# Attention block on eight cores: a store order, an operand in PSUM, a split of maxima and a residual are moved

**Trace summary.** One profiled execution on the slowest core, in us unless ns is written; L12 is line 12 of the kernel. 1 busy time (PEld: TensorE's weight loads), 2 busy tenths in 40 slices (PEclk: granted clock), 3 DMA queues, 4 the chain that ended last, 5 costly groups with the idle time before them and its releaser, 6 DMA issues.

```text
span 102.6 us, 3047 instructions; the slowest of 8 cores (95.4 to 102.6 us)
## 1 busy us (share of the span) xinstructions
PE 91.0 (89%) x1294; PEld 47.4 (46%) x1294; DVE 66.5 (65%) x133; ACT 60.9 (59%) x114; POOL 16.3 (16%) x37
## 2 busy tenths in 40 slices
PE   5866999999998749999999999998799999999760
PEld 2215222465844114654464643454356556657340
DVE  4975699889899933646859999999970200033641
ACT  5065755776320024764463388978899899993620
POOL 7940064063030520000003000300011000000000
PEclk9999999999999995555599999999999999999999
DMA  0799964952532321132000000000000000000002
GB/s 19 195 264 320 237 108 143 252 163 66 159 108 84 125 70 40 36 114 91 0 0 0 11 0 6 0 11 0 0 6 0 11 6 0 6 0 0 0 18 84
DMA packets 7210, 7.06 MB, mean 69 GB/s; under 512 B 1362, under 2 KB 5650, under 8 KB 7198
## 3 DMA queue, kind: packets, MB, share of 16 engines
q1 hardware_dynamic: 7198, 6.88, 23.9%
HBM read 4.80 MB, written 2.03 MB: 67 GB/s over the span
## 4 chain that ended last, share of the span: by engine, by line
PE 56%; DMA 15%; ACT 10%; SPq 8%; DVE 6%; issue 2%; DVEq 0%; ACTq 0%
PE ps L739 18%; PE ps L712 13%; PE ps L676 7%; ACT pr L961 5%; DMA q_scr<-qparts 4%; DMA xk<-in_x_keys 4%; DMA k_scr<-kparts 3%; DMA q<-rows_out 3%; SPq L439 3%; SPq L433 3%; PE ps L720 3%; PE ps L786 2%; PE ps L564 2%; PE ps L686 2%; PE ps L748 2%
## 5 line engine op out<-in xcount | busy, mean ns | idle before, releaser
L1098 DVE TENSOR_REDUCE negm<-ps 128x2 f32<-128x1024 f32 (+7 forms) x60 | 44.1, 793 | 10.3 <-PE ps L686 5.7
L961 ACT ACTIVATE pr<-ps 128x512 f32<-128x512 f32 (+1 forms) x58 | 37.7, 708 | 17.8 <-PE ps L720 17.1
L676 PE MATMUL ps<-kb,q 64*64 64x512 bf16 (+7 forms) x192 | 23.3, 365 | 0.0
L712 PE MATMUL ps<-q,kb 51*64 51x512 bf16 (+15 forms) x256 | 19.6, 316 | 3.3 <-DMA q<-rows_out 2.1
L739 PE MATMUL ps<-pr,vpad 128*32 128x256 f32 (+3 forms) x384 | 21.5, 342 | 0.2 <-ACT oraw L951 0.2
L712 PEld LDWEIGHTS ps<-q,kb 51*64 51x64 bf16 (+1 forms) x256 | 8.1, 114 | 11.9 <-issue 5.3
L739 PEld LDWEIGHTS ps<-pr,vpad 128*32 128x32 f32 x384 | 9.3, 111 | 6.8 <-issue 3.0
L676 PEld LDWEIGHTS ps<-kb,q 64*64 64x64 bf16 (+1 forms) x192 | 8.4, 113 | 6.4 <-issue 3.3
L720 PE MATMUL ps<-mq,mk 64*64 64x128 bf16 (+1 forms) x144 | 11.1, 224 | 0.0
L1111 DVE RECIPROCAL rden<-ps 128x16 f32<-128x16 f32 (+1 forms) x5 | 1.2, 238 | 14.7 <-PE ps L748 12.5
L686 PE MATMUL ps<-mk,mq 64*64 64x128 bf16 x128 | 10.7, 234 | 0.0
(11 more groups left out here) (92 smaller groups left out, 91.5 us busy)
## 6 DMA issues: line engine op xcount, KB each, us to landing
kb<-k_scr SPq DMA_DIRECT2D x12, 96.0 KB
rope<-in_rope SPq DMA_DIRECT2D x2, 512.0 KB, 7.1
k_scr<-kparts SPq DMA_DIRECT2D x2, 288.0 KB, 4.5
q<-q_scr SPq DMA_DIRECT2D x6, 96.0 KB
xk<-in_x_keys SPq DMA_DIRECT2D x2, 256.0 KB, 3.8
late<-in_late SPq DMA_DIRECT2D x1, 384.0 KB, 4.4
k_scr<-kparts SPq DMA_DIRECT2D x2, 192.0 KB, 3.0
q_scr<-qparts SPq DMA_DIRECT2D x1, 288.0 KB, 3.2
```

The lines of the kernel that those rows point to most:

```text
L676: mm = pe.matmul(ps[j * QB:(j + 1) * QB, b, at % BANK:at % BANK + n], q[HALF_AT[r], 2 * g + j, x * QB:(x + 1) * QB], kb[HALF_AT[r], c // H ...
L712: mm = pe.matmul(ps[keys, bank, col:col + (TILES - kt) * QB], kb[at, kt // HT, 2 * g + j, k0:k0 + QB], q[at, 2 * g + j, kt * QB:], start=( ...
L961: act.activation(pr[:, at:at + len(banks), :], ps[:, bank:bank + len(banks), :], ACT.Exp, scale=SCALE).then_inc(s_read, len(banks))
L1098: ins = dve.tensor_reduce(most, scores, AX_X, ALU.max, negate=True)
```

**Old kernel.**

| What | Value |
|---|---|
| device time, median of 3 (lowest, highest) | 106.61 us (104.13, 106.86) |
| profiled execution: its own time | 104.35 us |
| its span, slowest core (all cores) | 102.6 us (95.4 to 102.6) |
| busy: TensorE, VectorE, ScalarE, GpSimd | 91.0, 66.5, 60.9, 16.3 us |
| TensorE waits for the DMA `q<-rows_out` | 2.1 us, once |
| next longest waits of TensorE | 1.2 us (`warm`), 1.2 us (`pr`, in four), 1.1 us (`xn`) |

**Reference program.**

```python
# x: (4, 1024, 128) float32, 16 heads of 8
def attention(x, qkv_w, qkv_b, out_w, out_b):
    q, k, v = split_heads(x @ qkv_w + qkv_b)
    q, k = rotary(q), rotary(k)              # x1*cos - x2*sin, x1*sin + x2*cos
    scores = causal(q @ k.T * 8 ** -0.5)
    return merge_heads(softmax(scores) @ v) @ out_w + out_b
x = x + attention(layernorm(x), ...)
x = x + real(ifft(fft(layernorm(x)) @ w_complex)) + ffn_bias
```

**Change tried.** It has four parts. (1) The six DMAs of group 2 that stood ahead of the first row DMAs in SyncE's order are put behind them: queries and the first key half behind the rows of set (0, 0), the second key half behind those of set (0, 1). (2) The first rotary product of queries and of keys is written back into its PSUM bank, and the sum reads it from there; TensorE waits for the sums where it waited for the reads, one key projection stands ahead of two selections, and ScalarE takes the second half of the query rows ahead of the first key parts. (3) The last group's maxima are joined earlier and cut by VectorE instead of GpSimd. (4) The residual matmuls of the first half come behind the turn of the attention.

```diff
+JOIN_AFTER = SET_END[:HG - 1] + [[max(n for n, u in enumerate(UNITS[HG - 1]) if any(p[2] > 0 for p in u))]]
 # SyncE
             load_k(1, 1)
-            load_q(2)
-            load_k(2, 0)
             for g, n in SETS:
                 rows_to_q(g, n)
                 if (g, n) == (0, 0):
+                    load_q(2)
+                    load_k(2, 0)
+                if (g, n) == (0, 1):
                     load_k(2, 1)
-                if (g, n) == (0, 1):
                     load_q(3)
                     load_k(3, 0)
                     load_k(3, 1)
 # GpSimd
-            for g, n in SETS:
+            for g, n in SETS[:-1]:
                 cut_max(g, n)
 # TensorE
             project_k(1, 0)
             select_k(0, 1)
-            pe.wait_ge(q_read, 2)
+            pe.wait_ge(q_rotated, 2)
             select_q(0, 0)
             select_k(0, 2)
+            project_k(1, 1)
             select_q(0, 1)
             select_q(0, 2)
-            project_k(1, 1)
...
                         if n == 1:
-                            pe.wait_ge(k_read, 4)
+                            pe.wait_ge(k_rotated, 4)
...
+            turn_attention(0)
             residual(0)
-            turn_attention(0)
             turn_last(1)
 # ScalarE
             q_rows_out(0)
+            q_rows_out(1)
             for n in range(len(PIECES)):
                 first_part(1, n)
-            q_rows_out(1)
 # VectorE
-                    dve.scalar_tensor_tensor(out=kprod[:, half, j], in0=ps[:, K_BANK[half][j], :],
+                    turned = ps[:, K_BANK[half][j], :]
+                    dve.scalar_tensor_tensor(out=kprod[:, half, 1] if j else turned, in0=turned,
...
-                    dve.tensor_tensor(kprod[:, half, 0, c], kprod[:, half, 0, c], kprod[:, half, 1, c], ALU.add)
+                    dve.tensor_tensor(kprod[:, half, 0, c], ps[:, K_BANK[half][0], c], kprod[:, half, 1, c], ALU.add)
 # (the same for qprod, with Q_BANK)
...
-                    if SET_END[g][i] == u and (g, i) in JOINED_AT:
+                    if JOIN_AFTER[g][i] == u and (g, i) in JOINED_AT:
...
+            def last_cut(u):
+                g = HG - 1
+                dve.wait_ge(joined, JOINED_AT[g, 0] + 1)
+                dve.wait_ge(ring_read, RING_AT["max", g, u] + 1)
+                cut = [mcut[:, g, :, a, :] for a in range(PARTS)]
+                most = negm[:, g, 0, :, :]
+                own(dve.tensor_copy(cut[0], most))
+                dve.tensor_tensor(mrest[:, g, :, :], most, cut[0], ALU.subtract)
+                own(dve.tensor_tensor(cut[1], most, cut[0], ALU.subtract))
+                dve.tensor_tensor(cut[2], mrest[:, g, :, :], cut[1], ALU.subtract).then_inc(mcut_done, 1)
...
+                if (what, g, n) == ("max", HG - 1, SET_END[HG - 1][0]):
+                    last_cut(n)
```

More of the change, by code:

```diff
@@ L1059, in rotary_k @@
                 for c in PIECES:
-                    dve.tensor_tensor(kprod[:, half, 0, c], kprod[:, half, 0, c], kprod[:, half, 1, c], ALU.add).then_inc(k_rotated, 1)
+                    dve.tensor_tensor(kprod[:, half, 0, c], ps[:, K_BANK[half][0], c], kprod[:, half, 1, c], ALU.add).then_inc(k_rotated, 1)
             def rotary_q(j):
                 dve.wait_ge(q_projected, j + 1)
-                return dve.scalar_tensor_tensor(out=qprod[:, j].rearrange("p (t c) -> p t c", t=TILES),
+                out = qprod[:, 1] if j else ps[:, Q_BANK[0], :]
+                return dve.scalar_tensor_tensor(out=out.rearrange("p (t c) -> p t c", t=TILES),
                                                 in0=ps[:, Q_BANK[j], :].rearrange("p (t c) -> p t c", t=TILES),
@@ L1076, in _ @@
             for c in PIECES:
-                dve.tensor_tensor(qprod[:, 0, c], qprod[:, 0, c], qprod[:, 1, c], ALU.add).then_inc(q_rotated, 1)
+                dve.tensor_tensor(qprod[:, 0, c], ps[:, Q_BANK[0], c], qprod[:, 1, c], ALU.add).then_inc(q_rotated, 1)
             for n, c in enumerate(PIECES):
```

**Estimate beforehand.** TensorE, busy almost throughout, was taken to bound the kernel, with the slowest core setting the time. 96.9 us at full clock less 2.1 and 0.4, plus 1.75 outside the span, gave 96.2; timed-run loss made it 97.5, range 95.2 to 102.5.

**Effect.** Faster: a run takes 8.2% less time than it did.

| | before | after |
|---|---|---|
| device time, median (lowest, highest) | 105.62 us (104.13, 106.86), 4 runs | 95.75 us (95.62, 96.27), 4 runs |
| ratio | | 0.918, 95% interval 0.911 to 0.925 |
| spans of the 8 cores in the profile | 95.4 to 102.6 us | 93.2 to 94.1 us |
| lowest mean clock of a core | 0.923 | 0.988 |

What follows compares the result with a forecast made beforehand.

Steps and rivals of the forecast that it cites:

- The wait: At TensorE's longest wait, for the first rows: issuing their DMA at about 31.5 us removes the whole 2.1 us.
- The clock: Behind the wait for the first rows: without it no core falls to the lower clock, worth up to 5.7 us.
- The sum: Slowest core at full clock, 96.9 us, less 2.1, less 0.4, is 94.4; with 1.75 between span and device time 96.2.
- The amount added for timed runs: From the 96.2 us sum to 97.5: some loss in timed runs, above all where a core's clock still falls.
- The rotary sums: Queries' rotary sums on VectorE: 0.85 us goes if GpSimd's work slowed them and PSUM avoids it; 0.3 counted.
- The cut of the last maxima: Last maxima cut by VectorE: worth 0 to 0.3 us, since TensorE had other work then.
- The moved residual: At the turned attention: gives nothing, as ScalarE is at its output copy from 92.34 to 92.70 us.
- Group 2's later loads: Group 2's DMAs behind the rows: issued some 3 to 6 us later, their data wanted only behind 50 us.
- The strongest way to slower: Later loads and changed order open another idle stretch of some 2 us, the clock falls again: 109 us; slower 0.03.

**Why the prediction was right, and where its sizes were off.**

**The main cause.** The DMA that brings the first row maxima (the rows) had been issued behind four others that nobody wanted yet, the loads of group 2; TensorE sat idle for it for 1.1 to 2.3 us on every core, and in the profiled execution its clock on two of eight cores then was at half speed (1.2 GHz) for some 13 us. (The description of the change counts six DMAs ahead of the rows; four stood ahead of the first rows, two between the first and the second.) The time is that of the slowest core, so the whole kernel paid. With the wait filled by idle matmuls and nothing else changed, the kernel took 99.28 us against 107.15 for the kernel before on that chip: 7.9 us are the clock. With the DMAs reordered and nothing else changed it took 97.12: the other 2.2 us are the wait itself and what the idle matmuls took beyond it (on core 1 TensorE came to the rows 0.6 us later than before). With everything but the reordering it took 106.60, not told apart from the kernel before. The rows were ready at 31.42 us on core 1 of the kernel before and their DMA was issued at 34.20; between the two SyncE issued group 2's queries and keys:

```profile
31.22 1.45 SPq L439 DMA_DIRECT2D q<-q_scr  x2
...
32.71 1.45 SPq L433 DMA_DIRECT2D kb<-k_scr  x2
```

**The wait.** It was forecast that an earlier DMA would take away the whole wait of 2.1 us, the rows arriving at 34.6 us where TensorE comes at 35.2. That held: the DMA was issued at 31.14 us instead of 34.20, and TensorE started on the rows at 34.84 without waiting. It was not issued as the copy ended (30.48), since SyncE was still issuing group 1's keys, but there was slack for that.

**The clock.** It was forecast that without the idle stretch no core would fall to the lower clock, worth up to 5.7 us, the difference between two cores of one execution. The mechanism held: no core of the kernel after has a mean clock under 0.987 in any of its four runs, and the spans in the profile are 93.2 to 94.1 us. The size was too small for the timed runs, where the clock was worth 7.9 us: in the 13 executions of the kernel before that ran beside the experiments, three to six cores fell, and the slowest core had a mean clock down to 0.903 where that of the profiled execution has 0.933. A mean of 0.903 over 105.4 us would be some 20 us at half speed instead of 13, by estimate; why some cores stayed down longer, or whether they fell twice, is open. The filled wait shows that the idle stretch is the cause and does not merely go with the fall: with the rows' DMA issued about as late (34.05 us against 34.20), matmuls in the idle stretch alone kept the clock up. In the kernel before, core 1's stretches around the wait read:

```profile
34.00:38.00 4.00, 1.88 (x20) 1.00 0.30 93
38.00:42.00 4.00, 4.00 (x44) 0.51 0.11 38
42.00:46.00 4.00, 4.00 (x53) 0.50 0.30 92
46.00:50.00 4.00, 4.00 (x49) 0.50 0.18 62
```

and in the kernel after:

```profile
34.00:38.00 4.00, 4.00 (x66) 1.00 0.33 101
38.00:42.00 4.00, 4.00 (x83) 1.00 0.22 64
42.00:46.00 4.00, 4.00 (x92) 1.00 0.35 114
46.00:50.00 4.00, 4.00 (x88) 1.00 0.11 34
```

(busy time and matmuls, granted clock, DMA share, GB/s). TensorE is busy in both from 38 us on; only the number of matmuls tells that less work is done at half the clock, 146 against 263 in these 12 us.

**The sum.** The forecast took the span of core 4, 96.9 us, as that of the slowest core at the full clock, and took the wait of 2.1 us off it. But 2.1 us is the wait of core 1. Core 4's waits in the kernel before read:

```profile
PE ps L564 <- DVE kprod L1055: 1.6, 1, 1.6
PE ps L712 <- DMA q<-rows_out: 1.4, 1, 1.4
```

Its wait for the rows was 1.4 us, and it had lost another 1.6 us at the start, waiting for VectorE's first rotary product, where the kernel after loses 0.2. Its span fell by 3.3 us to 93.6. So the forecast of 94.4 us for the slowest span (94.1 measured) is close in part by luck. Core 3 shows the terms better: its clock held, its wait was 2.3 us, and its span fell from 96.7 to 93.5 us, by the wait and 0.9 us more.

**The amount added for timed runs.** The sum of the terms was 96.2 us, and 1.3 us were added, to 97.5, for cores whose clock might still fall. This step was mis-sized: no core had a mean clock under 0.987 in any of the four runs, and they took 95.62 to 96.27 us. The plain sum was within 0.5 us of the median of 95.75, with the luck just told.

**The rotary sums.** 0.85 us less on VectorE was forecast for the queries' two rotary sums with one operand in PSUM, if GpSimd's work was what slowed them, with 0.3 of it reaching the end. The sums fell from 1.61 to 0.75 us, and with both operands back in SBUF the kernel took 96.87 us against 96.59: 0.3 at the median, with overlapping ranges, so the size is not settled. The second part as a whole, this operand with a key projection and the second half of the query rows moved ahead, brought more: put onto the reordered DMAs, it took the kernel from 97.12 us to 96.54 (three executions of 96.19 to 96.86 and one of 98.60 with a core's mean clock at 0.977). The rest beyond the 0.3 would be the moved work, to which the forecast gave no term; no run shows it by itself. That GpSimd's work beside them was the reason is what the traces point to: two SBUF operands take 1.60 us beside its work and 0.76 without. In the Trainium skill, GPSIMD Engine Reference lists (section Specifications) that GpSimd shares its SBUF interfaces with VectorE, with contention where a VectorE instruction has two SBUF inputs; the trace agrees.

**The cut of the last maxima.** 0 to 0.3 us was forecast for cutting them on VectorE instead of GpSimd, and nothing is seen of it. The kernel without this part and without the moved residual took 96.54 us, the kernel after 96.59 on the same chip. The timeline of core 1 after shows why:

```profile
66.33 1.23 DVE L1103 TENSOR_REDUCE negm<-ps 128x2 f32<-128x1024 f32 x1 [0.44 <-PE ps L688]
...
68.16 0.17 DVE L1123 TENSOR_TENSOR mcut<-mrest,mcut 128x16 bf16<-128x16 f32 x1
...
68.17 1.07 PE L741 MATMUL ps<-pr,vpad 128*32 128x256 f32 x16
...
69.17 0.24 PE L699 MATMUL ps<-identb,mcut 128*48 128x128 bf16 x1
```

The cut ends at 68.33, 0.77 us behind the last reduction (67.56); on GpSimd it ended 1.32 us behind it (77.48 against 76.16). But TensorE has sixteen value matmuls in its queue ahead of the turn, and turns at 69.17, 1.61 us behind the reduction in both kernels.

**The moved residual.** Nothing was forecast from putting the residual matmuls behind the turn of the attention, because ScalarE would be at its output copy from 92.34 to 92.70 us and could not take the turned attention sooner. That reading missed that ScalarE then sat idle for 0.25 us, waiting for TensorE's turn. The kernel before, and below it the kernel after:

```profile
92.95 0.37 ACT L989 COPY aT<-ps 128x256 f32<-128x256 f32 x1 [0.25 <-PE ps L835]
...
83.97 0.38 ACT L991 COPY aT<-ps 128x256 f32<-128x256 f32 x1
```

Counted from the first turn of the last outputs (91.06 us before, 82.44 after), the copy starts 1.53 us behind it instead of 1.89, so it does come sooner. The gain goes no further: the matmuls that read the copy start 2.69 us behind that turn in both kernels, as TensorE has other matmuls in its queue ahead of them. So from the start of the first turn of the last outputs to the last sum's end it is 9.19 us after (82.44 to 91.63) and 9.21 before (91.06 to 100.27).

**Group 2's later loads.** It was forecast that they would come 3 to 6 us later and not be missed. On core 1 they were issued 1.5 to 2.3 us later, and TensorE has no wait for them. The strongest way to slower, another idle stretch of 2 us, did not come; the one DMA wait that is new around the rows is 0.66 us for group 1's keys, on core 1 alone.

**What to carry to other kernels.**

On a kernel timed by its slowest core, look at the span and clock of each core first: two cores 6 us longer than the rest at a clock of 0.93 are worth more than any engine's busy share, and the idle stretch just ahead of the fall is what to remove. SyncE's queue issues DMAs in order and took 0.7 to 0.8 us for each here, for the 3 KB of rows as for a load of 96 KB, so each one ahead delays a small one by that much: put what TensorE wants next in front. If the data can't come sooner, fill the wait: eleven matmuls that nobody needs brought 7.9 of 10 us here.

**What the runs showed of the hardware that was not expected.**

The fall does not follow the length of the wait alone. In one execution of the kernel before, the clock fell on core 1 behind a wait of 2.1 us and on core 7 behind 1.6, and did not fall on core 3 behind 2.3:

```profile
core 1: 102.6 us, clock 0.933
...
core 3: 96.7 us, clock 0.990
...
core 7: 102.3 us, clock 0.923
```

Among eight cores some core was hit every time: every run of the kernel before and of the one with only the DMA order taken back took 103.75 us or more, and every run of those without this wait, or with it filled, 99.83 or less. Nor did a wait of 1.1 us for group 1's keys, on core 1 of the kernel with the sums read from SBUF, bring the clock down there (mean 0.993). What decides between the cores is open here. The Trainium skill, in TensorE: Matmul & The Clock Gate, Part 1 on the HAM clock gate, says that the window in which the chip watches TensorE's activity is free-running, so that the same kernel varies from run to run. That would fit, but no run here varied the phase of the wait.

Once down, the clock stayed at half for some 13 us though TensorE was busy without a gap, on core 1 of the kernel before and on core 7 of the one with everything but the reordering. A stall of 2.1 us so cost core 1 some 5.7 us more, by its span beside core 4's: over twice its own length again.
